# First stage of a pre-norm layer rebuilt on token tiles: transposes in bf16, rotary embedding on even and odd dimensions, values kept in SBUF; four PSUM banks for the experts' first product

**Profile.** The page is one execution under the profiler, slowest core; times in us unless marked ns, Lnnn a source line. Parts: engine busy times, 40 slices in busy tenths (PEclk is TensorE's granted clock), DMA queues, the critical chain, the costliest instruction groups (busy, mean ns, idle before and its releaser), DMA issues.

```text
span 4284.4 us, 56843 instructions; the slowest of 8 cores (4079.1 to 4284.4 us)
## 1 busy us (share of the span) xinstructions
PE 3287.3 (77%) x18881; PEld 1551.2 (36%) x18881; DVE 1445.3 (34%) x2773; ACT 1506.0 (35%) x2217; POOL 738.9 (17%) x682
## 2 busy tenths in 40 slices
PE   1848888861677778888998987499899998999643
PEld 0313333320223222232232333266566665666311
DVE  0635565651644433332322322111111111111366
ACT  0111111110445567676878874022112222222122
POOL 1000000000010000000000000344444444444232
PEclk9878999985668889898999988699999999999755
DMA  9993112129142624331405106536335344324565
GB/s 177 114 123 87 50 50 67 42 63 202 58 89 64 123 60 82 57 83 40 89 24 89 39 14 127 195 50 203 55 85 161 63 124 117 68 46 129 134 201 170
DMA packets 157191, 408.77 MB, mean 95 GB/s; under 512 B 48643, under 2 KB 73620, under 8 KB 138204
## 3 DMA queue, kind: packets, MB, share of 16 engines
q0 software_dynamic: 82912, 231.53, 29.4%
q1 hardware_dynamic: 74004, 173.61, 13.0%
HBM read 598.89 MB, written 201.73 MB: 187 GB/s over the span
## 4 chain that ended last, share of the span: by engine, by line
PE 66%; DVE 11%; issue 7%; another core or an unknown queue 5%; ACT 5%; SPq 3%; DMA 2%; DVEq 0%; POOL 0%; ACTq 0%; POOLq 0%
PE pair L1099 14%; PE pair L1116 12%; PE pair L605 8%; PE pair L334 8%; PE pair L626 8%; PE pair L631 5%; PE pair L644 3%; PE pair L370 3%; ACT pr L745 2%; DVE avs L765 2%; SPq L520 2%; PE pair L348 1%; DMA y_d<-xt 1%; PE pair L377 1%
## 5 line engine op out<-in xcount | busy, mean ns | idle before, releaser
L745 ACT ACTIVATE pr<-pair 128x1024 bf16<-128x1024 f32 (+3 forms) x1152 | 1015.7, 987 | 463.5 <-PE pair L605 431.5
L1099 PE MATMUL pair<-xeT,w1s 128*128 128x256 bf16 x4992 | 587.9, 281 | 108.0 <-ACT hT L1137 96.9
L605 PE MATMUL pair<-qt_s,kt_s 64*128 64x512 bf16 (+3 forms) x2304 | 464.2, 394 | 213.6 <-ACT pr L745 129.3
L1137 ACT ACTIVATE hT<-pair,b1s 128x256 bf16<-128x256 f32 x624 | 257.8, 472 | 1043.1 <-PE pair L1099 893.6
L626 PE MATMUL pair<-pr,vh_s 128*64 128x512 bf16 (+3 forms) x2304 | 481.9, 413 | 151.9 <-DVE pr L757 78.0
L1099 PEld LDWEIGHTS pair<-xeT,w1s 128*128 128x128 bf16 x4992 | 499.1, 101 | 198.7 <-issue 120.6
L1116 PE MATMUL pair<-w2s,hT 128*128 128x512 bf16 x2496 | 548.1, 379 | 8.7 <-issue 8.3
L631 PE MATMUL pair<-pr,ones 128*64 128x512 bf16 (+3 forms) x2304 | 461.4, 394 | 0.0
L605 PEld LDWEIGHTS pair<-qt_s,kt_s 64*128 64x128 bf16 x2304 | 129.7, 94 | 716.2 <-issue 716.1
L584 POOL DMA_INDIRECT X_d<-xrow,slot x64 | 63.0, 984 | 1673.4 <-DVE ln2T L883 1658.3
L1116 PEld LDWEIGHTS pair<-w2s,hT 128*128 128x128 bf16 x2496 | 242.0, 98 | 297.6 <-issue 16.2
(11 more groups left out here) (158 smaller groups left out, 3012.3 us busy)
## 6 DMA issues: line engine op xcount, KB each, us to landing
w1c<-w1l POOLq DMA_DIRECT2D x32, 1024.0 KB, 52.3
w2c<-w2l POOLq DMA_DIRECT2D x32, 1024.0 KB, 50.2
xin<-xT SPq DMA_DIRECT2D x8, 2048.0 KB, 14.2
xt<-x_tm SPq DMA_DIRECT2D x32, 512.0 KB
y_d<-xt SPq DMA_DIRECT2D x32, 512.0 KB, 2.6
acc_d<-xt SPq DMA_DIRECT2D x32, 512.0 KB, 2.8
af<-acc_d SPq DMA_DIRECT2D x32, 512.0 KB, 4.4
yf<-y_d SPq DMA_DIRECT2D x32, 512.0 KB, 6.2
```

The lines of the kernel that those rows point to most:

```text
L605: m = e.matmul(pair[i % 2][:, hs * T + c0:(hs + 1) * T], kt_s[hs * 64:hs * 64 + 64, hp * S + kt * 128:hp * S + (kt + 1) * 128], qt_s[g % 4 ...
L745: e.activation(p3[:, :, c0:T], s3[:, :, c0:T], AF.Exp, scale=0.125).then_inc(ac_exp, 1)
L1099: m = e.matmul(bank[i % 2][:, (fc % 2) * TE:(fc % 2 + 1) * TE], w1s[t % 2][:, dc * FF + fc * 128:dc * FF + (fc + 1) * 128], xeT[t % 2][:, ...
L1137: e.activation(hT[:, fc * TE:(fc + 1) * TE], bank[i % 2][:, (fc % 2) * TE:(fc % 2 + 1) * TE], AF.Relu, bias=b1s[:, 32 * (t % 2) + fc:32 * ...
```

**Timings so far.**

| | us |
|---|---|
| median of 3 runs (lowest, highest) | 4290.33 (4283.0, 4302.48) |
| profiled execution: time, span of its slowest core | 4285.98, 4284.4 |
| cores 0 to 3, span | 4079.1 to 4098.1 |
| cores 4 to 7, span | 4233.9 to 4284.4 |
| busy: TensorE, ScalarE, VectorE, GpSimd | 3287.3, 1506.0, 1445.3, 738.9 |

**Computes.**

```python
# x: (8, 4096, 1024), 16 heads of 64, 8 experts, top 2, hidden size 2048
x = x + attn(layernorm(x))        # q, k, v = h @ Wq.T, h @ Wk.T, h @ Wv.T; rotary embedding
                                  # on q and k (pairs 2j, 2j+1); causal softmax(q k / 8) v @ Wo.T
x = x + ffn(layernorm(x))         # logits = h @ Wg + bg; top 2, softmax of the two values;
                                  # relu(h @ W1[e] + b1[e]) @ W2[e] + b2[e], mixed; then
                                  # gamma * layernorm(mixed + h) + beta
# rotary: r_even = x_even*cos - x_odd*sin;  r_odd = x_even*sin + x_odd*cos
```

**Modification.** The input is read in token tiles of 128 x 1024 (three buffers). VectorE takes mean and variance along the row, ScalarE normalises to bf16, TensorE transposes the tile in bf16 and ScalarE evicts it; this is done for the next block between the products of the present one. The columns of Wq and Wk are reordered so that one product gives the even dimensions of four heads and the next the odd ones, in two halves of a PSUM pair; VectorE multiplies the pair by the cosine and by the sine and combines the halves, and each unit (64 in all) is stored with two DMAs. Values come out with tokens on the partitions and stay in SBUF. Wq and Wk are loaded in four pieces each. The casts of the experts' weights are divided otherwise. In the experts, the first product has four banks, and the transposes of the next tile use the two banks of the second half of the second product.

```diff
+    vh_s = salloc("vh_s", [128, NKT * D], BF16)
...
+    xin = [salloc(f"xin{i}", [128, D], F32) for i in range(3)]
+    xn = [salloc(f"xn{i}", [128, D], BF16) for i in range(2)]
+    xnT = [salloc(f"xnT{i}", [128, 8 * T], BF16) for i in range(2)]
+    lst = [salloc(f"lst{i}", [128, 20], F32) for i in range(2)]
+    tcos = [salloc(f"tcos{i}", [128, 2 * T], F32) for i in range(2)]
+    tsin = [salloc(f"tsin{i}", [128, 2 * T], F32) for i in range(2)]
+    rst = [salloc(f"rst{i}", [128, 2 * T], BF16) for i in range(4)]
...
+    CAST = [12, 12, 8, 8, 8, 8, 8, 0, 0]
...
     def sp_qkv(e):
+        e.dma_start(epss[:, :], epsd).then_inc(k_in, 16)
+        for g in range(3):
+            x_tile(e, g)
+        e.dma_start(cs[:, :], ctabd).then_inc(cs_in, 16)
+        e.dma_start(ss[:, :], stabd).then_inc(cs_in, 16)
         e.dma_start(ones_r[:, :], onesd).then_inc(k_in, 16)
...
         e.dma_start(id_f[:, :], idd).then_inc(k_in, 16)
...
         e.dma_start(rcst[:, :], rcstd).then_inc(k_in, 16)
...
+        x_tile(e, 3)
+        for b in range(NT):
+            for u in range(8):
+                if u % 2 == 0 and b + 1 < NT:
+                    x_tile(e, 4 * (b + 1) + u // 2)
+                n = 8 * b + u
+                dst = q_sp if u < 4 else k_sp
+                grp = u % 4
+                e.wait_ge(dv_ro, 2 * n + 2)
+                rows = dst[grp * 256:(grp + 1) * 256, b * T:(b + 1) * T]
+                for eo in range(2):
+                    e.dma_start(rows.rearrange("(h e j) t -> e h j t", h=4, e=2)[eo],
+                                rst[n % 4][:, eo * T:(eo + 1) * T]).then_inc(st_out[n % 4], 16)
+    def x_tile(e, g):
+        if g >= 3:
+            e.wait_ge(ac_xn, g - 2)
+        e.dma_start(xin[g % 3][:, :], x_tm[g * 128:(g + 1) * 128, :]).then_inc(xin_in[g % 3], 16)
     def pool_qkv(e):
...
+        e.dma_start(id_b[:, :], idd).then_inc(id_in, 16)
+        for w_sb, src, done in ((wq_s, wqt, wq_in), (wk_s, wkt, wk_in)):
+            for grp in range(4):
+                e.dma_start(
+                    w_sb[:, grp * 2048:(grp + 1) * 2048].rearrange("p (kc d) -> p kc d", kc=8),
+                    src[:, grp * 256:(grp + 1) * 256].rearrange("(kc p) d -> p kc d", p=128),
+                ).then_inc(done[grp], 16)
+        e.dma_start(wv_s.ap().rearrange("p (kc d) -> p kc d", kc=8),
+                    wvt.rearrange("(kc p) d -> p kc d", p=128)).then_inc(wv_in, 16)
+        e.dma_start(utri[:, :], utrid).then_inc(id_in, 16)
+        e.dma_start(ones2[:, :], ones2d).then_inc(id_in, 16)
         e.dma_start(X_d[PAD0:PAD0 + 128, :], zrowd).then_inc(pad_in, 16)
         e.dma_start(acc_d[S:S + 128, 0:512].bitcast(I32), zrowd[:, 0:512]).then_inc(pad_in, 16)
         e.dma_start(acc_d[S:S + 128, 512:1024].bitcast(I32), zrowd[:, 0:512]).then_inc(pad_in, 16)
...
+        cast_w(e, 0, CAST[0])
     def pe_qkv(e):
...
+        def turn(g):
+            e.wait_ge(ac_xn, g + 1)
+            if g >= 2:
+                e.wait_ge(ac_xt, g - 1)
+            pt = bank[6 + g % 2].bitcast(BF16)
             for dc in range(8):
...
+                m = e.transpose(pt[:, dc * 128:(dc + 1) * 128],
+                                xn[g % 2][:, dc * 128:(dc + 1) * 128], id_b[:, :])
+            m.then_inc(pe_tx, 1)
+        def qk(b, u):
+            n = 8 * b + u
+            w_sb, w_done = (wq_s, wq_in) if u < 4 else (wk_s, wk_in)
+            grp = u % 4
+            if b == 0:
+                e.wait_ge(w_done[grp], 16)
+            if n >= 2:
+                e.wait_ge(dv_rm, 2 * (n - 2) + 2)
+            for eo in range(2):
+                for kc in range(8):
+                    m = e.matmul(pair[n % 2][:, eo * T:(eo + 1) * T],
+                                 w_sb[:, grp * 2048 + kc * 256 + eo * 128:
+                                      grp * 2048 + kc * 256 + (eo + 1) * 128],
+                                 xnT[b % 2][:, kc * T:(kc + 1) * T],
+                                 start=(kc == 0), stop=(kc == 7))
+            m.then_inc(pe_qk, 1)
+        def values(b, tt):
+            g = 4 * b + tt
+            if g == 0:
+                e.wait_ge(wv_in, 16)
+            for half in range(2):
+                if g:
+                    e.wait_ge(ac_v, 2 * (g - 1) + half + 1)
+                for kc in range(8):
+                    m = e.matmul(bank[4 + half][:, :],
+                                 xnT[b % 2][:, kc * T + tt * 128:kc * T + (tt + 1) * 128],
+                                 wv_s[:, kc * 1024 + half * 512:kc * 1024 + (half + 1) * 512],
+                                 start=(kc == 0), stop=(kc == 7))
+                m.then_inc(pe_v, 1)
+        e.wait_ge(id_in, 48)
+        for g in range(4):
+            turn(g)
+        for b in range(NT):
+            e.wait_ge(ac_xt, 4 * b + 4)
+            for u in range(8):
+                qk(b, u)
+                if u % 2 and b + 1 < NT:
+                    turn(4 * (b + 1) + u // 2)
+            for tt in range(4):
+                values(b, tt)
     def dve_qkv(e):
         e.memset(pfx[:, :], 0.0).then_inc(dv_one, 1)
...
+        def stats(g):
+            f = lst[g % 2]
+            if g >= 2:
+                e.wait_ge(ac_xn, g - 1)
+            e.wait_ge(xin_in[g % 3], 16 * (g // 3 + 1))
+            for half in range(2):
+                e.bn_stats(f[:, 6 * half:6 * half + 6],
+                           xin[g % 3][:, half * 512:(half + 1) * 512]).then_inc(dv_bn, 1)
+            e.wait_ge(dv_bn, 4 * g + 2)
+            e.bn_aggr(f[:, 12:14], f[:, 0:12]).then_inc(dv_bn, 1)
+        def shift(g):
+            f = lst[g % 2]
+            e.wait_ge(ac_rs, 2 * g + 2)
+            e.wait_ge(dv_bn, 4 * g + 3)
+            e.scalar_tensor_tensor(f[:, 16:17], f[:, 12:13], -1.0, f[:, 15:16],
+                                   ALU.mult, ALU.mult).then_inc(dv_bn, 1)
+        def rope(b, u):
+            n = 8 * b + u
+            tc, ts = tcos[n % 2], tsin[n % 2]
+            src = pair[n % 2].ap().rearrange("p (e t) -> p e t", e=2)
+            if n >= 2:
+                e.wait_ge(dv_ro, 2 * (n - 2) + 2)
+            e.wait_ge(pe_qk, n + 1)
+            for dst, tab in ((tc, cs), (ts, ss)):
+                e.tensor_tensor(
+                    dst.ap().rearrange("p (e t) -> p e t", e=2), src,
+                    tab[:, b * T:(b + 1) * T].unsqueeze(1).to_broadcast([128, 2, T]),
+                    ALU.mult).then_inc(dv_rm, 1)
+            if n >= 4:
+                e.wait_ge(st_out[n % 4], 32 * (n // 4))
+            e.wait_ge(dv_rm, 2 * n + 2)
+            e.tensor_sub(rst[n % 4][:, 0:T], tc[:, 0:T], ts[:, T:2 * T]).then_inc(dv_ro, 1)
+            e.tensor_add(rst[n % 4][:, T:2 * T], ts[:, 0:T], tc[:, T:2 * T]).then_inc(dv_ro, 1)
+        for g in range(4):
+            stats(g)
+            shift(g)
+        e.wait_ge(cs_in, 32)
+        for b in range(NT):
+            for u in range(8):
+                g = 4 * (b + 1) + u // 2
+                ahead = u % 2 == 0 and b + 1 < NT
+                if ahead:
+                    stats(g)
+                rope(b, u)
+                if ahead:
+                    shift(g)
     def act_qkv(e):
         e.wait_ge(k_in, 16 * NCONST)
...
+        def normalise(g):
+            f = lst[g % 2]
+            e.wait_ge(dv_bn, 4 * g + 3)
+            e.activation(f[:, 14:15], f[:, 13:14], AF.Ln, bias=epss[:, 0:1]).then_inc(ac_rs, 1)
+            e.wait_ge(ac_rs, 2 * g + 1)
+            e.activation(f[:, 15:16], f[:, 14:15], AF.Exp, scale=-0.5).then_inc(ac_rs, 1)
+            e.wait_ge(dv_bn, 4 * g + 4)
+            if g >= 2:
+                e.wait_ge(pe_tx, g - 1)
+            e.activation(xn[g % 2][:, :], xin[g % 3][:, :], AF.Identity,
+                         bias=f[:, 16:17], scale=f[:, 15:16]).then_inc(ac_xn, 1)
+        def turned(g):
+            b, tt = g // 4, g % 4
+            if b >= 2:
+                e.wait_ge(pe_v, 8 * (b - 1))
+            e.wait_ge(pe_tx, g + 1)
+            e.activation(
+                xnT[b % 2].ap().rearrange("p (dc t) -> p dc t", dc=8)[:, :, tt * 128:(tt + 1) * 128],
+                bank[6 + g % 2].bitcast(BF16).rearrange("p (dc t) -> p dc t", dc=8),
+                AF.Identity).then_inc(ac_xt, 1)
+        for g in range(4):
+            normalise(g)
+            if g:
+                turned(g - 1)
+        turned(3)
+        for b in range(NT):
+            if b + 1 < NT:
+                for tt in range(4):
+                    normalise(4 * (b + 1) + tt)
+                    turned(4 * (b + 1) + tt)
+            for tt in range(4):
+                g = 4 * b + tt
+                for half in range(2):
+                    e.wait_ge(pe_v, 2 * g + half + 1)
+                    e.activation(vh_s[:, g * D + half * 512:g * D + (half + 1) * 512],
+                                 bank[4 + half][:, :], AF.Identity).then_inc(ac_v, 1)
...
-        def v_load(c):
-            e.dma_start(
```

(172 more changed lines are left out.)

17 lines of the change are left out of this document (removed).

**Estimate beforehand.** First-stage blocks were priced by VectorE's work, input-tile waits and partly overlapped values. Gains of 290 (first stage), 95 (attention's start) and 75 (experts), less 20 for casts, gave 440 us: 3850 us, between 3730 and 3960.

**Effect.** The kernel now needs 4.9% less time.

The changed kernel took 4158.48 us (median of 4 runs, 4063.45 to 4258.09) against 4288.7 us for the kernel before, in 4 runs; ratio 0.9513, 95% interval 0.9431 to 0.9595. The ratio leaves out executions in which one die ran markedly slower; the median doesn't. The profiled execution took 4063.45 us, with a span of 4061.8 us. It is faster, but by about 210 us where 440 were forecast.

The account below looks back on a forecast made before the run.

Parts of the forecast that it names:

- the first stage: Projections before attention: without fp32 sums, swaps and transposes on TensorE, the stage ends near 650 us, 290 us earlier.
- What bounds a block: First stage: VectorE's work, four 5 us waits for input tiles and partly overlapped values make about 63 us per block.
- The start: First stage: TensorE waits for constants queued behind all the weights, so its start stays near 85 us.
- Casts in the first stage: First stage: casts filling the DMA queues add 75 us, taken from the like of a 53 us wait.
- Start of attention: Before attention: without the values' 8 MB, the wait for loads from 942 to 1070 us shrinks to about 30, gaining 95.
- Denser casts in attention: Attention: more casts of the experts' weights early on cost perhaps 20 us.
- The experts: Experts' first product: four banks take away most of TensorE's 94.7 us wait for the relu, gaining 75 us.
- The strongest slower end that was named: VectorE's tile wait costs 53 us every block, experts are weight-bound, denser casts hold up attention: 4330 us; slower, chance 0.02.

**Why the prediction was wrong.**

The forecast was 3850 us, between 3730 and 3960; measured were 4063 us in the profiled execution and a ratio of 0.951. **Main cause of the outcome:** the first stage fell from 944 to 741 us, as TensorE lost its fp32 sums, swaps and transposes (busy 82 us a block before, 50 after; read from the rows, no run puts them back). It did not fall further because each input tile was asked for too late (145 us, shown by asking earlier) and because the casts of the experts' weights, which share the DMA engines, held up a tile for 98 us. Attention gave back 82 us on a core of the die that ends earlier: with the casts divided as before it took 114 us less. Of the rest of the gain, 86 us on the slowest core came from the experts.

On the slowest core 440 us were forecast and 222.6 came. The step that failed most is the start of attention, forecast as a gain of 95 us and measured as a loss of 26; next come the first stage, 290 us forecast and 203 measured, and attention's other blocks, 20 us of loss forecast and 36 measured. The experts gave 86 where 75 were forecast.

- **What bounds a block: right in kind, short in size.** Forecast were 63 us per block: 39 of VectorE's work, four waits of 5 us for an input tile, and a part of the values' product. Measured were 74: 34.7 us of work, four waits of 7.1 us, and 9.6 us ahead of the first unit (57.6 us in six blocks). With the tile asked for one step earlier, and nothing else changed, a block took 54 us and the stage 596 in place of 741. That one change is worth 145 us of the stage, and the ratio went from 0.951 to 0.927.
- **The start: right.** TensorE was forecast to begin near 85 us, as its first wait counts constants that are queued behind all weights; its first products stand at 84.7 us. Before the transposes that feed them, TensorE stood until the last constant behind the weights had landed (core 0):

```profile
74.65 1.86 PE L321 MATMUL pair<-id_b,xn 128*128 128x128 bf16 x16 [74.65 <-DMA ones<-ones2d]
```

Loading the weights in pieces shows no gain there.
- **Casts in the first stage: near in size, from a row that was misread.** 75 us were added, 98 measured. Without casts there the stage ended at 645 us, 96 earlier. The term was taken from a wait of 53 us "for input" in the kernel before. The chain names no source for that wait; VectorE's waits there (core 5, 230 to 310 us) show that it was for a store of k:

```profile
DVE kst L427 <- DMA k_sp<-kst: 53.6, 1, 53.6
```

That the size came out near is luck. In the changed kernel too stores stand behind the wait: SyncE's four stores ahead of the tile took it 34.69 us to issue, and the tile itself another 36.14. With the tiles in a queue of their own VectorE waited 86.8 us for these stores.
- **Start of attention: wrong sign.** A gain of 95 us was forecast because 8 MB of values needn't be loaded; the first block took 19 us more. What failed is that the forecast counted what was taken out of the queues and not what was put in: 12 casts in place of 5. With the casts divided as before (5 in this block) it took 138 us, 35 less than the 173 of the kernel before: that, and not 95, is what the change without denser casts was worth here. With no casts it took 91.
- **How 12 casts make a wait of 102 us.** Both queues took 441 packets from 820 to 850 us, 0.01 MB against 3.21 MB: the DMA engines gave each queue one packet in turn. A load of 1024 pieces of 32 bytes therefore goes through behind 1024 of the casts' packets, 64 on each engine at about 1.0 us (30 us x 16 engines x 94.9% / 441): some 66 us, an estimate from these rows (in the trace's DMA records the pieces go out from 800 to 880 us, 80 us), and q tiles queued behind it wait. The Trainium skill, DMA: Bandwidth & Descriptors, section Queues, rings and completion order, says that each engine alternates between its queues packet by packet; the trace agrees in this stretch, with 441 to 441, a packet here being one piece. With those pieces in the casts' own queue the wait was 31 us. While casts run, this load is thus priced by its pieces, not its bytes.
- **Stores fare worse: one packet to four.** While the stores of q went out in the first stage, from 120 to 150 us on core 0, the same two queues took:

```profile
q0 software_dynamic: 445, 3.24, 100.9%
q1 hardware_dynamic: 111, 0.11, 1.3%
```

In the DMA records of this core an input tile leaves 16 packets of 4 bytes behind its 128 pieces, and a store only 4 behind its 128. The likely reading is that such a store runs on 4 of the 16 engines and takes turns with the casts on those alone, 32 pieces on each at about 1.1 us (30 us x 16 engines x 100.9% / 445): some 35 us a store, an estimate. The records do not name the engine and no run changes the stores' shape, so this is not shown.
- **Moving one victim frees another.** With the tiles alone in ScalarE's queue their wait fell to 1.6 us and the stores' rose to 86.8; with the router's weights moved to the casts' queue, 33 of 75 us came back in attention's later blocks, and on the die that ended later so much that the slowest core gained nothing (4073 us against 4062). Only moving the casts behind attention's first block (145 us less on a core) took both out at once, and 53 us still returned in later blocks.
- **Denser casts in attention: 20 us forecast, 63 measured.** VectorE waits for a store of x + attention before it can go on: 53.8 us in four blocks before, 121.6 after, 60.2 with the casts as before, 181.5 with up to 12 per block. On the slowest core the blocks grew by 36 us.
- **The experts: a row of one core taken for all.** 75 us were forecast from 94.7 us of waiting for the relu on the slowest core. Core 0 of the kernel before had no such wait, and its experts took 1128 us, as against 1129 with four banks on a core of the earlier die; a tile takes 28.7 us either way (TensorE's own time). On the die that ends later the experts took 1185 us against 1271, and with two banks put back 1229 to 1275 again, with 95.6 us of that wait. As the slowest core sets the time, this part counted, and the 75 came near for the metric.
- **The strongest slower end that was named** (VectorE waits 53 us for a tile in every block) didn't come: past the casts a tile's wait was 7.1 us. It rested on the same misread row.

The sum on cores of the earlier die: 203 - 19 - 63 + 0 = 121 us, by the spans 122. On the slowest cores: 203 - 26 - 36 + 86 - 3 = 224, by the spans 222.6.

**What to carry to other kernels.**

Ask for an input where its buffer comes free, not where its consumer stands: a wait of 7 us, four times a block, cost 145 us. When a change takes transfers out, list what it puts into the same engines at the same moment, and count the pieces that a load which others wait for has to get through. Before a wait is turned into a gain, look whether every core has it, and by VectorE's or TensorE's own waits what it was for.

**What was not expected of the hardware.**

- While casts ran, a queue of 32-byte pieces moved 0.01 MB in 30 us, packet for packet with 3.21 MB of casts. SyncE itself stood 39.68 us in issuing a load of one row. Four stores took it 34.69 us to issue and a tile 36.14 us while casts ran, and 4.79 and 0.44 us when they had ended:

```profile
93.60 34.69 SPq L289 DMA_DIRECT2D q_sp<-rst  x4
128.37 36.14 SPq L295 DMA_DIRECT2D xin<-x_tm  x1
201.21 4.79 SPq L289 DMA_DIRECT2D q_sp<-rst  x4
206.10 0.44 SPq L295 DMA_DIRECT2D xin<-x_tm  x1
...
752.86 39.68 SPq L526 DMA_DIRECT2D bgs<-bgd  x1
792.64 37.89 SPq L511 DMA_DIRECT2D qt_s<-q_sp  x4
```

(SyncE's DMA issues in the changed kernel, core 0, 0 to 260 and 748 to 825 us: start, length.) The issue waited as well as the transfer.

- TensorE's clock fell in the gaps that VectorE left. The values' 64 products took 16.33 us after an idle time of 6.5 us and eight transposes, where 64 such products at full clock take 13.81. The granted clock was 0.50 (the lower of its two levels, 1.2 GHz) from 385 to 390 us and 1.00 (2.4 GHz) from 395 us. TensorE in the changed kernel, core 5:

```profile
384.81 1.01 PE L321 MATMUL pair<-id_b,xn 128*128 128x128 bf16 x8 [6.52 <-ACT xn L433]
385.62 16.33 PE L350 MATMUL pair<-wv_s,xnT 128*128 128x512 bf16 x64
```

The granted clock was 0.84 to 0.87 in blocks of 74 us and 0.97 in those of 54, and TensorE's busy time in a block 50.1 and 45.5 us: closing the wait for the tile gave back this time too.

- One die of the two spent 56 (four banks) to 143 us (two) more in the experts, by one core of each, and it was not always the same die. With two banks TensorE waited for the relu there (94.7 us). With four it did not; instead it stood 31.5 us with nothing shown that it waited for, and the granted clock was 0.97 to 0.99 where the other die had 1.00. The cause is open. In the run with two banks put back, two cores of one die went through the experts at a granted clock of 0.81 to 0.83 beside two at 0.99 to 1.00, and took 1352 to 1354 us against 1128.
